# Two exchanges of rows ahead of feed-forward blocks 0 and 1, issued by two engines instead of one

## The chip, the cores and the metric

One core of one Trainium2 chip. The metric is the device time of the program in microseconds (us), the median over runs. Engines in the profile: PE is TensorE (matmul), PEld its weight load, DVE VectorE, ACT ScalarE, POOL GpSimd, SP SyncE; SPq is SyncE issuing a DMA.

## The reference

A block of a transformer with adaptive layer norm, in float32, on x of 2 x 4096 rows of 512. In short:

```python
mod = (silu(c) @ wmod).reshape(2, 6, 1, 512)      # sa, ca, ga, sb, cb, gb
h = layernorm(x) * (1 + ca) + sa
x = x + ga * attn(h)
h = layernorm(x) * (1 + cb) + sb
x = x + gb * ffn(h)                               # relu(h @ W1 + b1) @ W2 + b2, 512 -> 2048 -> 512
```

`attn` mixes each row with the one before it (six mixes), projects them by six 512 x 512 matrices (decay, k, alpha, v, r, g), runs the recurrence `state = state * decay + alpha * k * v` along the rows, normalizes `r * state` in groups of 32 columns, gates it by g and projects it by `W_out`. The gates ga and gb are kept away from zero by a minimum of 0.25.

## The kernel before, in words

The 8192 rows are 16 blocks of 512. The program has two halves, one after the other on each engine: `attention` goes through the 16 blocks and writes o to DRAM, then `feed_forward` goes through the same 16 blocks. Every float32 product is done as three products of rounded parts (`split_product`, L67 to L69: hi x hi, hi x lo, lo x hi), so each operand needs a hi part (a cast or copy) and a lo part (a subtraction, on DVE or POOL).

Each block needs its normalized rows transposed, [rows, columns] to [columns, rows]. DVE transposes within squares of 32 x 32 (`turn_rows`, L1051; `turn_blocks`, L1808), and 16 transfers of 64 KB from SBUF to SBUF, in runs of 32 numbers (128 bytes), put the squares in place: for q in 4 and j in 4, each moves group j of source partitions group q. This is the exchange: `exchange_rows` of `attention` (L423 to L431) and `turn` of `feed_forward` (L1638 to L1647). All of them are issued by SyncE. Behind it ScalarE applies scale and shift (`modulated`, L751 and L1740) into hT, and waits for all 16 transfers; DVE then makes h_hi and h_lo from hT (`split_h`, L1316 and L1318, L1815 and L1817), which TensorE needs.

Two of these exchanges stand in straight code, between the halves and in the first feed-forward block:

- That of feed-forward block 0 is issued in `sync` of `attention` (`exchange_rows(blocks, first_n)`), with the last attention block under way: first_n holds its normalized rows and takes the exchanged ones. Ahead of it on SyncE are the loads of W1; behind it are, in order, `load_w2(0)` (L501), the stores of four output tiles (`store_o`, L421), a load of x, and the loads of W2 parts 1 and 2 (they wait until the g projection has ended on TensorE). On ScalarE the order is written out by hand in `last_body`: `copy_output(j, 1)` (L781), `modulated(blocks, ...)`, `copy_output(j, 2)` and `(j, 3)`, hi part of W2 part 0 (L146), the four g outputs (L716), and then the feed-forward's first relu (L1747). `copy_output` 2 and 3 wait until the stores of tiles 0 and 1 have landed, as they use the same two slots of o_stage. On DVE, `last_body` has `use_r` (L1112), the lo part of W1 part 0 (L152), the turn of the attention result (L1119; it overwrites the source of the exchange and waits for it), `split_h`, and the group sums (L1129).
- That of feed-forward block 1 is issued by `turn(1)` as the first thing of SyncE in `feed_forward`. On ScalarE the body of block 0 has `relu(0, j)` for j from 0 to 15, then `modulated(1, c)`.

In a feed-forward block TensorE runs up(i, j), 12 matmuls, for j from 0 to 15, and down(i, j - 2), 12 matmuls, behind it from j = 2 on, then down 14 and 15. Between up and down of a chunk lie relu on ScalarE (L1747), hid_hi on DVE (L1824) and hid_lo on POOL (L1899). down(0, 0) also needs the lo part of W2 part 0, which DVE makes behind its first hid_hi (`alongside(0)`: two `group_center`, L1135, and `part_lo`, L152). TensorE's order between the halves is: g projection of the last attention block, then up(0, 0), up(0, 1), up(0, 2), down(0, 0), and so on; the output projection of the last attention block is put in ahead of up(0, 9).

The later blocks' exchanges are issued by SyncE in a loop.

Of the kernel before, what the change touches and what calls it, by code (L numbers as in the profile page):

```python
# [26 lines left out]
P = 128  # L27
# [3 lines left out]
SUB = TOK // P  # L31
HEADS = 16
GROUP = D // HEADS
RUNS = TOK // GROUP
INTER = 2048
JC = INTER // P
# [152 lines left out]
def attention(nc, ctx, x, o_out, gate_dram, mixes, w_proj, w_out, b_out, gn, cT_in, c_rows, wmod,  # L189
# [9 lines left out]
    blocks = tokens // TOK  # L199
# [7 lines left out]
    def sem(name):  # L207
        return ctx.enter_context(nc.semaphore(name))
# [7 lines left out]
    first_o, first_n = first[:, 0], first[:, 2]  # L216
# [4 lines left out]
    xt, u = x2t[:, 0], x2t[:, 1]  # L221
# [8 lines left out]
    xn = under(nc, "xn", [P, SUB, D])  # L230
# [105 lines left out]
    rows_turned = sem("rows_turned")  # L336
    rows_in = sem("rows_in")
    blocks_turned = sem("blocks_turned")
# [16 lines left out]
    QUARTERS = P // GROUP  # L355
    EXCHANGE = 16 * QUARTERS ** 2
    row_blocks = turned[:].rearrange("p c t -> p (c t)")\
# [43 lines left out]
    wmod_view = wmod.rearrange("(k p) n -> p k n", p=P)  # L401
    part_view = wmod_t.rearrange("(n p) k -> n p k", p=P)
    gate_views = [row.rearrange("o (b c p) -> p (o c) b", b=batches, p=P) for row in gate_dram]
    def sync(sp):
        def load_part(n):
            wait(sp, part_summed, batches * n)
# [13 lines left out]
            sp.wait_ge(out_copied, SUB * j + s + 1)  # L420
            sp.dma_start(o_view[SUB * j + s], o_stage[:, s % 2]).then_inc(o_stored[s % 2], 16)  # L421

        def exchange_rows(b, target=xt):  # L423

            sp.wait_ge(rows_turned, SUB * b)
            for q in range(QUARTERS):
                part = row_blocks[q * GROUP:(q + 1) * GROUP]
                for j in range(QUARTERS):
                    whole = target[j * GROUP:(j + 1) * GROUP]\
                        .rearrange("e c (s q r) -> e (c s) q r", s=SUB, r=GROUP)  # L430
                    sp.dma_start(whole[:, :, q, :], part[:, j]).then_inc(rows_in, 16)  # L431

        def body(i, parts, last_part=False):
            load_x(i + 1)
# [82 lines left out]
        load_w1(2)  # L517
        phase_done(3)
        load_w1(3)
        exchange_rows(blocks, first_n)  # L520
        phase_done(4)
        load_w2(0)
        for s in range(SUB):
# [140 lines left out]
    def scalar(act):  # L664
# [70 lines left out]
        def modulated(b, chunks):  # L735

            act.wait_ge(current_set, 2 * b + 1)
            wait(act, mix_ready, PIECES * b)
            if 0 in chunks and not (isinstance(b, int) and b == 0):
                act.activation(hT[:, :, 0:1], hT[:, :, TOK:TOK + 1], ACT.Copy,  # L740
                               scale=keep_now[:]).then_inc(carried, 1)
            for c in chunks:
                if c == 0:
                    wait(act, carried, b)
                if isinstance(b, int) and b == 0:
                    act.wait_ge(t_done, c + 1)
                    turned_x = ps[:, KC + c]
                else:
                    act.wait_ge(rows_in, EXCHANGE * b)
                    turned_x = (first_n if isinstance(b, int) and b == blocks else xt)[:, c, :]  # L750
                act.activation(hT[:, c, 1:], turned_x, ACT.Identity,  # L751
                               bias=current[:, 0, c:c + 1], scale=current[:, 1, c:c + 1])\
                   .then_inc(h_ready, 1)
# [23 lines left out]
        def copy_output(j, s):  # L777
            act.wait_ge(out_done, SUB * j + s + 1)
            act.wait_ge(silu_rows_set, 1)
            wait(act, o_stored[s % 2], 16 * (2 * j + s // 2))  # L780
            act.activation(o_stage[:, s % 2], aux(s + 1), ACT.Copy).then_inc(out_copied, 1)  # L781
# [117 lines left out]
        def last_body(i):  # L899
            j = i - 1  # L900
            pieces(i, 4, 5)
            group_square(j, 3)
            pieces(i, 5, 7)
            out_of_psum(i, 0, (0, 1))
            pieces(i, 7, 8)
            out_of_psum(i, 0, (2, 3))
            for c in range(KC - 1):
                pieces(i, 8 + c, 9 + c)
                group_affine(j, c)
            out_of_psum(i, 1, (0, 1))  # L910
            pieces(i, 11, 12)
            out_of_psum(i, 1, (2, 3))
            group_affine(j, 3)
            pieces(i, 12, 15)
            out_of_psum(i, 2, (0, 1))
            pieces(i, 15, 16)
            out_of_psum(i, 2, (2, 3))
            for n in range(16, 20):
                y_hi_chunk(j, n - 16)
                pieces(i, n, n + 1)  # L920
            act.wait_ge(first_step, 2 * SUB)
            weight_hi(act, w1_in[0], w_raw[:, 0], w_hi[:, 0], f_hi_set)
            pieces(i, 20, 23)
            for s in range(SUB):
                layer_norm(i + 1, s)
            pieces(i, 23, 24)
            out_of_psum(i, 4, (0, 1))
            copy_output(j, 0)
            out_of_psum(i, 4, (2, 3))
            weight_hi(act, w1_in[1], w_raw[:, 1], w_hi[:, 1], f_hi_set)  # L930
            copy_output(j, 1)
            modulated(blocks, range(KC))
            copy_output(j, 2)
            copy_output(j, 3)
            weight_hi(act, w2_in[0], w_raw[:, KC], w_hi[:, KC], f_hi_set)
            out_of_psum(i, 5, range(KC))
# [605 lines left out]
def feed_forward(nc, ctx, shared, x, o, out, modulation, hT, batches, seq):  # L1542
# [6 lines left out]
    blocks = tokens // TOK  # L1549
# [19 lines left out]
    xt, xn, h_hi, h_lo = shared.x2t, shared.xn, shared.h_hi, shared.h_lo  # L1569
# [25 lines left out]
    blocks_turned = sem("f_blocks_turned")  # L1595
    turned_in = sem("turned_in")
# [23 lines left out]
    hT_blocks = hT[:].rearrange("p c t -> p (c t)")[:, 0:KC * TOK]\  # L1620
        .rearrange("p (j n r) -> p j n r", j=P // GROUP, r=GROUP)
    up_bank = [ps[:, 0], ps[:, 1]]
    sums = [ps[:, 2 + s] for s in range(SUB)]

    def sync(sp):
        def load_x(b):
            sp.wait_ge(stored, 16 * (b - 1))
            sp.wait_ge(x_in, 16 * (b - 1))
            sp.dma_start(xt[:, b % 2], x_view[bass.ds(SUB * b, SUB)].rearrange("s p d -> p s d"))\
              .then_inc(x_in, 16)  # L1630

        def load_o(b):
            sp.wait_ge(out_ready, SUB * (b - 1))
            sp.wait_ge(o_in, 16 * b)
            sp.dma_start(xn[:], o_view[bass.ds(SUB * b, SUB)].rearrange("s p d -> p s d"))\
              .then_inc(o_in, 16)

        def turn(b):  # L1638


            sp.wait_ge(blocks_turned, SUB * b)
            for q in range(P // GROUP):
                part = hT_blocks[q * GROUP:(q + 1) * GROUP]
                for j in range(P // GROUP):
                    whole = xn[j * GROUP:(j + 1) * GROUP]\
                        .rearrange("e c (s q r) -> e (c s) q r", s=SUB, r=GROUP)
                    sp.dma_start(whole[:, :, q, :], part[:, j]).then_inc(turned_in, 16)  # L1647

        def store(b):
            sp.wait_ge(out_ready, SUB * (b + 1))  # L1650
            sp.dma_start(out_view[bass.ds(SUB * b, SUB)].rearrange("s p d -> p s d"), xt[:, b % 2])\
              .then_inc(stored, 16)

        turn(1)
        with sp.Fori(1, blocks - 1) as i:
            load_o(i + 1)
            store(i - 1)
            load_x(i + 1)
            turn(i + 1)
        store(blocks - 2)  # L1660
        for s in range(SUB):
            b = blocks - 1
            sp.wait_ge(out_ready, SUB * b + s + 1)
            sp.dma_start(out_view[SUB * b + s], xt[:, b % 2, s, :]).then_inc(last_stored[s], 16)
        sp.wait_ge(stored, 16 * (blocks - 1))
        for s in range(SUB):
            sp.wait_ge(last_stored[s], 16)
# [65 lines left out]
    def scalar(act, alongside):  # L1733
        def modulated(b, c):

            if c == 0:
                act.wait_ge(current_set, b)
                act.wait_ge(h_lo_set, KC * b)
                act.wait_ge(turned_in, 16 * TURNS * b)
            act.activation(hT[:, c, 1:], xn[:, c, :], ACT.Identity,  # L1740
                           bias=current[:, 0, c:c + 1], scale=current[:, 1, c:c + 1])\
               .then_inc(h_ready, 1)

        def relu(i, j):
            wait(act, hid_lo_set, JC * i + j - 1)
            act.wait_ge(up_done, JC * i + j + 1)
            act.activation(hid[:, j % 2], up_bank[j % 2], ACT.Relu, bias=b1[:, j:j + 1])\  # L1747
               .then_inc(relu_done, 1)

        def body(i, after):  # L1750
            for j in range(JC):
                relu(i, j)
                if isinstance(i, int) and i == 0:
                    alongside(j)
                    if j == JC - 1:
                        for c in range(KC):
                            modulated(1, c)
                elif after and T_AT <= j < T_AT + KC:
                    modulated(i + 1, j - T_AT)

        body(0, True)
        with act.Fori(1, blocks - 1) as i:
            body(i, True)
        body(blocks - 1, False)
# [243 lines left out]
```

## Time and profile before

| | us |
|---|---|
| median of 3 runs | 2671.43 |
| lowest to highest | 2670.51 to 2672.27 |
| the profiled execution | 2670.9 |
| its span | 2668.6 |

Busy shares of the span: PE 99%, PEld 81%, DVE 67%, ACT 42%, POOL 28%. The granted TensorE clock is at its full level in all 40 slices. All profile times are from the start of the span. A row of a timeline is one instruction, or several alike in a row (x16) with the time that they take together; what is in brackets is the idle time of the engine before it and what ended it. Issues of DMAs are shown on SPq with the time that the issue takes, not the transfer.

### The profile page before, as it was taken

To read this page: it belongs to the slowest core of one execution; us is meant where nothing else is said; L and a number is where in the kernel's file an instruction comes from. 1 tells how busy PE (TensorE), PEld (TensorE's weight loads), DVE (VectorE), ACT (ScalarE), POOL (GpSimd) and SP (SyncE) were. 2 spreads that over 40 slices of the span, in tenths; PEclk is the share of its full clock that TensorE was granted. 3 is DMA by queue.
4 is the path that set the end of the run, shared out by engine and by line. 5 is a ranking of instruction groups with operands and counts; after the bars stand their busy time and mean duration, and the time that the engine had idled before them with its cause. 6 is when DMAs were issued, how large, how long until landed. Compare 5 with 4: busy or idle time off the path is not lost.

```text
span 2668.6 us, 35461 instructions
## 1 busy us (share of the span) xinstructions
PE 2635.5 (99%) x11544; PEld 2161.2 (81%) x11544; DVE 1795.5 (67%) x2853; ACT 1119.1 (42%) x1823; POOL 744.7 (28%) x685
## 2 busy tenths in 40 slices
PE   8899999999999999998999999999999999999999
PEld 5688888888888888886878888888888888888887
DVE  7999999988999999987654445454544354445442
ACT  7667777777677776765311111111111111111111
POOL 1332112333321123322522232222222222222222
PEclk9999999999999999999999999999999999999999
DMA  5122211111121112134121221112120212022110
GB/s 197 26 49 50 51 36 43 43 45 42 47 51 51 36 43 48 44 94 126 64 75 23 56 63 47 47 31 63 47 63 16 63 50 60 16 63 59 51 32 16
DMA packets 321571, 141.87 MB, mean 53 GB/s; under 512 B 268801, under 2 KB 268929, under 8 KB 321537
## 3 DMA queue, kind: packets, MB, share of 16 engines
q1 hardware_dynamic: 321536, 141.46, 20.2%
q8 instruction: 17, 0.28, 0.1%
q14 instruction: 18, 0.14, 0.0%
HBM read 75.34 MB, written 33.57 MB: 41 GB/s over the span
## 4 chain that ended last, share of the span: by engine, by line
PE 92%; DVE 4%; ACT 1%; issue 1%; DMA 1%; SPq 0%; POOL 0%; DVEq 0%; POOLq 0%; ACTq 0%
PE ps L67 30%; PE ps L69 30%; PE ps L68 30%; DVE mixed_in L1059 1%; PE ps L601 1%; DVE w_lo L1064 1%; DMA part_tile<-in_wmod_t 0%; SPq L1647 0%; PE ps L567 0%; DVE w_lo L152 0%; DMA o<-o_stage 0%; ACT w_hi L146 0%; DVE x2t L1098 0%; DVE turned L1135 0%; DVE w_lo L1079 0%
## 5 line engine op out<-in xcount | busy, mean ns | idle before, releaser
L1899 POOL TENSOR_TENSOR hid_lo<-hid,hid_hi 128x512 fp32r<-128x512 f32 x256 | 379.8, 1484 | 991.2 <-DVE hid_hi L1824 991.2
L1747 ACT ACTIVATE hid<-ps,b 128x512 f32<-128x512 f32 x256 | 176.2, 688 | 1032.9 <-PE ps L69 1032.9
L67 PE MATMUL ps<-w_hi 128*128 128x512 f32 x1520 | 593.7, 391 | 10.5 <-DVE x2t L1090 4.3
L68 PE MATMUL ps<-w_lo,w_hi 128*128 128x512 f32 x1520 | 592.3, 390 | 0.0
L69 PE MATMUL ps<-w_hi,w_lo 128*128 128x512 f32 x1520 | 592.2, 390 | 0.0
L1824 DVE CAST hid_hi<-hid 128x512 fp32r<-128x512 f32 x256 | 109.5, 428 | 708.3 <-PE ps L69 614.8
L67 PE MATMUL ps<-h_hi,w_hi 128*128 128x512 f32 x1024 | 399.3, 390 | 6.7 <-DVE h_lo L1318 2.8
L67 PE MATMUL ps<-w_hi,hid_hi 128*128 128x512 f32 x1024 | 398.7, 389 | 2.6 <-DVE w_lo L152 2.0
L68 PE MATMUL ps<-h_lo,w_hi 128*128 128x512 f32 x1024 | 398.4, 389 | 0.0
L69 PE MATMUL ps<-h_hi,w_lo 128*128 128x512 f32 x1024 | 398.4, 389 | 0.0
L68 PE MATMUL ps<-w_lo,hid_hi 128*128 128x512 f32 x1024 | 398.4, 389 | 0.0
L69 PE MATMUL ps<-w_hi,hid_lo 128*128 128x512 f32 x1024 | 398.3, 389 | 0.0
L681 ACT ACTIVATE w_hi<-mixed_in 128x512 fp32r<-128x512 f32 x380 | 240.1, 632 | 276.1 <-PE ps L69 257.2
L67 PEld LDWEIGHTS ps<-w_hi 128*128 128x128 f32 x1520 | 285.5, 188 | 76.0 <-DVE x2t L1090 5.8
L69 PEld LDWEIGHTS ps<-w_hi,w_lo 128*128 128x128 f32 x1520 | 285.7, 188 | 59.6
L68 PEld LDWEIGHTS ps<-w_lo,w_hi 128*128 128x128 f32 x1520 | 285.7, 188 | 58.6 <-issue 0.2
L1064 DVE TENSOR_TENSOR w_lo<-mixed_in,w_hi 128x512 fp32r<-128x512 f32 x380 | 262.4, 691 | 77.2 <-ACT w_hi L681 76.6
L1059 DVE SCALAR_TENSOR_TENSOR mixed_in<-hT,unmix,mixed_in 128x512 f32<-128x512 f32 x380 | 280.2, 737 | 0.1
L673 ACT ACTIVATE mixed_in<-hT,mix 128x512 f32<-128x512 f32 x380 | 271.7, 715 | 2.3 <-DVE w_lo L1064 2.3
L1495 POOL TENSOR_TENSOR g_var<-g_sum,share 128x16 f32<-128x16 f32 x64 | 33.0, 516 | 802.5 <-DVE g_sum L1140 802.5
L67 PEld LDWEIGHTS ps<-h_hi,w_hi 128*128 128x128 f32 x1024 | 192.1, 188 | 50.0 <-DVE h_lo L1817 4.6
L67 PEld LDWEIGHTS ps<-w_hi,hid_hi 128*128 128x128 f32 x1024 | 192.3, 188 | 43.8 <-DVE w_lo L152 2.9
(135 smaller groups left out, 3406.0 us busy)
## 6 DMA issues: line engine op xcount, KB each, us to landing
x2t<-in_x SPq DMA_DIRECT2D x31, 1024.0 KB, 5.4
o<-o_stage SPq DMA_DIRECT2D x64, 256.0 KB, 2.0
x2t<-turned SPq DMA_DIRECT2D x240, 64.0 KB, 2.3
xn<-o SPq DMA_DIRECT2D x15, 1024.0 KB, 6.2
xn<-hT SPq DMA_DIRECT2D x240, 64.0 KB, 2.3
out<-x2t SPq DMA_DIRECT2D x15, 1024.0 KB, 8.0
w_raw<-in_W SPq DMA_DIRECT2D x8, 1024.0 KB, 6.0
part_tile<-in_wmod_t SPq DMA_DIRECT2D x16, 256.0 KB, 2.6
```

The costliest lines, as they stand in the source:

```text
L67: pe.matmul(acc, a_hi, b_hi, start=first, stop=False)
L68: pe.matmul(acc, a_hi, b_lo, start=False, stop=False)
L69: return pe.matmul(acc, a_lo, b_hi, start=False, stop=last)
L601: last = pe.matmul(proj_bank(o), w_raw[:, 0, k, o * P:(o + 1) * P], piece_tile(0, k), start=k == 0, stop=k == KC - 1)
L673: act.activation(piece_tile(b, n), hT[:, c, 0:TOK], ACT.Copy, scale=mix[:, n:n + 1]).then_inc(prev_scaled, 1)
L681: act.activation(in_hi[:, n % HI_RING], mixed_in[:, n % F32_RING], ACT.Copy)\
L1059: dve.scalar_tensor_tensor(made, hT[:, c, 1:1 + TOK], unmix[:, n:n + 1], made, ALU.mult, ALU.add).then_inc(mix_ready, 1)
L1064: dve.tensor_tensor(in_lo[:, n % HI_RING], mixed_in[:, n % F32_RING], in_hi[:, n % HI_RING].bitcast(F32), ALU.subtract)\
L1495: pool.tensor_tensor(g_var[:, c, :], g_sum[:, c, :], share[:], ALU.mult)\
L1747: act.activation(hid[:, j % 2], up_bank[j % 2], ACT.Relu, bias=b1[:, j:j + 1])\
L1824: dve.tensor_copy(hid_hi[:, j % 2], hid[:, j % 2]).then_inc(hid_hi_set, 1)
L1899: pool.tensor_tensor(hid_lo[:, j % 2], hid[:, j % 2], hid_hi[:, j % 2].bitcast(F32), ALU.subtract).then_inc(hid_lo_set, 1)
```

## The change

The exchange becomes a function of the engine that issues it and of the source groups q that it moves. In both places SyncE issues q = 0 and 1 (eight transfers) and ScalarE q = 2 and 3 (eight), each after the same wait for DVE's transposes; both count up the same semaphore, and the waits for all 16 stay. On ScalarE the first group stands behind `copy_output(j, 1)`, ahead of `modulated`; the second behind `relu(0, 14)`. The exchanges in loops stay with SyncE.

```diff
--- before.py
+++ after.py
@@ -401,6 +401,16 @@
     wmod_view = wmod.rearrange("(k p) n -> p k n", p=P)
     part_view = wmod_t.rearrange("(n p) k -> n p k", p=P)
     gate_views = [row.rearrange("o (b c p) -> p (o c) b", b=batches, p=P) for row in gate_dram]
+    def exchange(engine, b, target, quarters):
+
+        engine.wait_ge(rows_turned, SUB * b)
+        for q in quarters:
+            part = row_blocks[q * GROUP:(q + 1) * GROUP]
+            for j in range(QUARTERS):
+                whole = target[j * GROUP:(j + 1) * GROUP]\
+                    .rearrange("e c (s q r) -> e (c s) q r", s=SUB, r=GROUP)
+                engine.dma_start(whole[:, :, q, :], part[:, j]).then_inc(rows_in, 16)
+
     def sync(sp):
         def load_part(n):
             wait(sp, part_summed, batches * n)
@@ -420,15 +430,8 @@
             sp.wait_ge(out_copied, SUB * j + s + 1)
             sp.dma_start(o_view[SUB * j + s], o_stage[:, s % 2]).then_inc(o_stored[s % 2], 16)
 
-        def exchange_rows(b, target=xt):
-
-            sp.wait_ge(rows_turned, SUB * b)
-            for q in range(QUARTERS):
-                part = row_blocks[q * GROUP:(q + 1) * GROUP]
-                for j in range(QUARTERS):
-                    whole = target[j * GROUP:(j + 1) * GROUP]\
-                        .rearrange("e c (s q r) -> e (c s) q r", s=SUB, r=GROUP)
-                    sp.dma_start(whole[:, :, q, :], part[:, j]).then_inc(rows_in, 16)
+        def exchange_rows(b, target=xt, quarters=range(QUARTERS)):
+            exchange(sp, b, target, quarters)
 
         def body(i, parts, last_part=False):
             load_x(i + 1)
@@ -517,7 +520,7 @@
         load_w1(2)
         phase_done(3)
         load_w1(3)
-        exchange_rows(blocks, first_n)
+        exchange_rows(blocks, first_n, (0, 1))
         phase_done(4)
         load_w2(0)
         for s in range(SUB):
@@ -929,6 +932,7 @@
             out_of_psum(i, 4, (2, 3))
             weight_hi(act, w1_in[1], w_raw[:, 1], w_hi[:, 1], f_hi_set)
             copy_output(j, 1)
+            exchange(act, blocks, first_n, (2, 3))
             modulated(blocks, range(KC))
             copy_output(j, 2)
             copy_output(j, 3)
@@ -1622,6 +1626,16 @@
     up_bank = [ps[:, 0], ps[:, 1]]
     sums = [ps[:, 2 + s] for s in range(SUB)]
 
+    def exchange(engine, b, quarters):
+
+        engine.wait_ge(blocks_turned, SUB * b)
+        for q in quarters:
+            part = hT_blocks[q * GROUP:(q + 1) * GROUP]
+            for j in range(P // GROUP):
+                whole = xn[j * GROUP:(j + 1) * GROUP]\
+                    .rearrange("e c (s q r) -> e (c s) q r", s=SUB, r=GROUP)
+                engine.dma_start(whole[:, :, q, :], part[:, j]).then_inc(turned_in, 16)
+
     def sync(sp):
         def load_x(b):
             sp.wait_ge(stored, 16 * (b - 1))
@@ -1635,23 +1649,15 @@
             sp.dma_start(xn[:], o_view[bass.ds(SUB * b, SUB)].rearrange("s p d -> p s d"))\
               .then_inc(o_in, 16)
 
-        def turn(b):
-
-
-            sp.wait_ge(blocks_turned, SUB * b)
-            for q in range(P // GROUP):
-                part = hT_blocks[q * GROUP:(q + 1) * GROUP]
-                for j in range(P // GROUP):
-                    whole = xn[j * GROUP:(j + 1) * GROUP]\
-                        .rearrange("e c (s q r) -> e (c s) q r", s=SUB, r=GROUP)
-                    sp.dma_start(whole[:, :, q, :], part[:, j]).then_inc(turned_in, 16)
+        def turn(b, quarters=range(P // GROUP)):
+            exchange(sp, b, quarters)
 
         def store(b):
             sp.wait_ge(out_ready, SUB * (b + 1))
             sp.dma_start(out_view[bass.ds(SUB * b, SUB)].rearrange("s p d -> p s d"), xt[:, b % 2])\
               .then_inc(stored, 16)
 
-        turn(1)
+        turn(1, (0, 1))
         with sp.Fori(1, blocks - 1) as i:
             load_o(i + 1)
             store(i - 1)
@@ -1752,7 +1758,9 @@
                 relu(i, j)
                 if isinstance(i, int) and i == 0:
                     alongside(j)
-                    if j == JC - 1:
+                    if j == JC - 2:
+                        exchange(act, 1, (2, 3))
+                    elif j == JC - 1:
                         for c in range(KC):
                             modulated(1, c)
                 elif after and T_AT <= j < T_AT + KC:
```

## Rows read from the trace of the kernel before

**Rows 1.** The page's first lines: span, and busy time by engine.

```profile
span 2668.6 us, 35461 instructions
...
PE 2635.5 (99%) x11544; PEld 2161.2 (81%) x11544; DVE 1795.5 (67%) x2853; ACT 1119.1 (42%) x1823; POOL 744.7 (28%) x685
```

**Rows 2.** Timeline of PE: start us, length us, instruction [idle before, releaser].

```profile
1247.43 0.39 PE L69 MATMUL ps<-w_hi,w_lo 128*128 128x512 f32 x1
1250.63 0.47 PE L67 MATMUL ps<-h_hi,w_hi 128*128 128x512 f32 x1 [2.81 <-DVE h_lo L1318]
...
1263.17 0.50 PE L67 MATMUL ps<-w_hi,hid_hi 128*128 128x512 f32 x1 [1.95 <-DVE w_lo L152]
...
1350.71 0.39 PE L67 MATMUL ps<-w_hi,hid_hi 128*128 128x512 f32 x1
...
1353.20 0.39 PE L69 MATMUL ps<-w_hi,hid_lo 128*128 128x512 f32 x1
1356.14 0.50 PE L67 MATMUL ps<-h_hi,w_hi 128*128 128x512 f32 x1 [2.55 <-DVE h_lo L1817]
...
1359.33 0.50 PE L67 MATMUL ps<-h_hi,w_hi 128*128 128x512 f32 x1
```

**Rows 3.** Timeline of SP at both exchanges and a loop's; then line L431.

```profile
1233.49 11.70 SPq L431 DMA_DIRECT2D first<-turned  x16
1245.24 0.62 SPq L501 DMA_DIRECT2D w_raw<-in_W  x1
1245.90 8.27 SPq L421 DMA_DIRECT2D o<-o_stage  x4
...
1340.38 11.87 SPq L1647 DMA_DIRECT2D xn<-hT  x16
...
1501.92 10.75 SPq L1647 DMA_DIRECT2D xn<-hT  x16
...
L431 SPq DMA_DIRECT2D first<-turned x16: 612/629/1643, 1233.5 to 1244.6; - x16
```

**Rows 4.** Timeline of ACT, columns as in rows 2.

```profile
1233.26 0.61 ACT L781 ACTIVATE o_stage<-ps 128x512 f32<-128x512 f32 x1
...
1246.94 2.93 ACT L751 ACTIVATE hT<-first,current 128x512 f32<-128x512 f32 x4 [12.89 <-DMA first<-turned]
1252.60 1.21 ACT L781 ACTIVATE o_stage<-ps 128x512 f32<-128x512 f32 x2 [2.73 <-DMA o<-o_stage]
...
1257.42 0.72 ACT L1747 ACTIVATE hid<-ps,b 128x512 f32<-128x512 f32 x1
...
1340.09 0.69 ACT L1747 ACTIVATE hid<-ps,b 128x512 f32<-128x512 f32 x1 [4.75 <-PE ps L69]
...
1354.02 2.93 ACT L1740 ACTIVATE hT<-xn,f_current 128x512 f32<-128x512 f32 x4 [7.80 <-DMA xn<-hT]
```

**Rows 5.** Timeline of DVE, columns as in rows 2.

```profile
1239.28 2.29 DVE L152 TENSOR_TENSOR w_lo<-w_raw,w_hi 128x2048 fp32r<-128x2048 f32 x1
1246.95 2.49 DVE L1119 STREAM_TRANSPOSE turned<-gates 128x512 f32<-128x512 f32 x4 [5.38 <-DMA first<-turned]
...
1253.59 2.46 DVE L1129 TENSOR_REDUCE g_sum<-turned 128x16 f32<-128x512 f32 x4
1258.17 0.43 DVE L1824 CAST hid_hi<-hid 128x512 fp32r<-128x512 f32 x1 [2.13 <-ACT hid L1747]
...
1260.83 2.28 DVE L152 TENSOR_TENSOR w_lo<-w_raw,w_hi 128x2048 fp32r<-128x2048 f32 x1
...
1348.25 0.43 DVE L1824 CAST hid_hi<-hid 128x512 fp32r<-128x512 f32 x1 [5.01 <-PE ps L69]
```

**Rows 6.** Windows: stretch, length, busy of each engine, PEclk, DMA share, GB/s.

```profile
1340.40:1354.00 13.60, 13.19 (x59) 10.58 (x57) 0.85 (x2) 1.06 (x2) 2.58 (x2) 1.00 0.74 136
1501.90:1515.00 13.10, 13.10 (x60) 10.84 (x59) 0.85 (x2) 1.91 (x3) 2.58 (x2) 1.00 0.50 80
```

**Rows 7.** Timeline of POOL, columns as in rows 2.

```profile
1348.76 1.29 POOL L1899 TENSOR_TENSOR hid_lo<-hid,hid_hi 128x512 fp32r<-128x512 f32 x1 [4.15 <-DVE hid_hi L1824]
```

## The prediction

> **What bounds the kernel now.** I read the page's first part, then the idle time of TensorE in order of time, then for each stall the engines it hangs on, and last the DMA queue. TensorE is busy 2635.5 us of a span of 2668.6 us [rows 1], so a change elsewhere pays only where it closes a gap in TensorE's work. Around the two exchanges there are four gaps, and a slow first pass beside each of two of them. One block of 12 matmuls (L67 to L69) without a wait takes 2.72 us: eleven distances from start to start, 1350.71 to 1353.20, are 2.49 us, 0.227 us each [rows 2].
>
> First exchange [rows 2]: the last attention matmul starts at 1247.43, so the feed-forward block could begin at 1247.66. Its up(0,0) begins at 1250.63 and down(0,0) at 1263.17. Up to there lie 36 matmuls, 8.17 us of work, so the stage loses 1263.17 - 1247.66 - 8.17 = 7.3 us: 2.8 us ahead of up(0,0) for h_lo, about 1.1 us inside it because DVE needs 4.2 us for four chunks of h_hi and h_lo (from the end of its turn, about 1249.4, to the sums at 1253.59 [rows 5]), 1.06 us each, and TensorE uses one in 0.68 us, about 1 us for the first relu and 2.3 us for w_lo of W2. Second exchange: the last matmul of down(0,15) starts at 1353.20, up(1,0) begins at 1356.14 and its fourth chunk at 1359.33. Without a wait that chunk would start at 1353.43 + 2.04 = 1355.47: 3.9 us lost. 7.3 + 3.9 = 11.2 us is the most that these two places can give back.
>
> What they hang on: SyncE issues the first 16 transfers from 1233.49 for 11.70 us and the second 16 from 1340.38 for 11.87 us. In a loop the same 16 take 10.75 us, 0.67 us each (0.63 us plus a gap); in the straight code one issue of each group takes some 1 us more (maximum 1.64) [rows 3]. The last of the first group is issued at 1244.56, and ACT's modulation (L751) and DVE's turn (L1119) both start 2.4 us later, at 1246.94 and 1246.95 [rows 4, 5]. So the transfers come at the pace of the issue, not of the DMA engines: in the loop's exchange those are busy 0.50 of 13.1 us, 6.6 us for 16 transfers, 0.41 us each [rows 6].
>
> **The change, part by part.** Removed from SyncE: 8 of 16 issues, twice, 8 x 0.67 = 5.4 us each time. Added to ScalarE: 8 issues and a wait, twice. No row shows a DMA issued by ScalarE. Its price is bounded by the nearest rows: below by 0.61 us, the shortest issue of this form on SyncE, above by 1.64 us, the longest [rows 3]. I take 0.67 us, since the form is the same. Whether two engines issue at once is not seen either: bounded by wholly at once and wholly in turn. I take at once, as transfers of 0.41 us leave room beside issues of 0.67 us.
>
> First exchange. SyncE's first issue at 1233.49 shows that the turns have ended, and ScalarE has ended its copy at 1233.87 [rows 3, 4], so both queues start within 0.5 us. ScalarE's eighth is issued by 1239.3, SyncE's, with the long issue among them, ends at 1239.9. The DMA engines have 6.6 us of work from 1234 on, to 1240.7. I set the landing at 1242.5, 4.5 us earlier than 1246.95. Three chains follow.
>
> DVE is busy until 1241.57 with w_lo of W1 [rows 5], so a landing earlier than that would bring it nothing. From landing L its chain is 2.49 us turn, 4.2 us of h splits, 2.46 us of sums, then 4.94 us from the cast of hid_hi to the end of w_lo (1258.17 to 1263.11): L + 14.1, or 1256.6.
>
> h_lo: the first chunk is ready at L + 3.7 = 1246.2, the fourth at 1249.4; TensorE wants them at 1247.66 and 1249.70. No stall, up to L = 1242.8.
>
> ScalarE: its L751 takes 2.93 us and ends at 1245.4. Behind it stand copies 2 and 3, which wait for stores 0 and 1, and these stand on SyncE behind load_w2(0). Now store 0 is issued at 1245.90 and lets the copy go at 1252.60, 6.7 us later [rows 3, 4]. It moves by the 8 issues, to 1240.5; I add 0.4 us because the 1 MB load ahead of it now meets the tail of the exchange: copy at 1247.6, 5.0 us earlier. From copy to relu(0,0) is 4.8 us of full work (copies, w_hi of W2, g_sig): 1252.4 instead of 1257.42. This is the last of the chains: hid_hi, w_lo and down(0,0) move with relu by 5.0 us, 1263.17 to 1258.2. What is late next is again the store behind the weight load; the gain is 5.0 us, of a possible 7.3.
>
> The g projections on TensorE from 1234 to 1247.66 need nothing that ScalarE does after 1233.9, so its 5.4 us of issuing there is hidden by the wait of 12.89 us that L751 has now [rows 4]. load_w2(1) and (2) stand behind stores 2 and 3 and move with the copies. Everything up to the second exchange moves as one.
>
> Second exchange (times of before). The turns have ended at 1340.38. ScalarE has ended relu(0,14) at 1340.78 [rows 4], issues until 1346.2, or 1347.3 with a long issue among them, and only then comes to relu(0,15). Who waits: hid_hi(15) on DVE, which starts at 1348.25 because of down(0,13) [rows 5], then hid_lo on POOL, 1.29 us [rows 7], and down(0,15) at 1350.71. A relu of 0.69 us that starts by 1347.5 costs nothing. Without that cover every microsecond of delay past it would move down(0,15). The landing: two broadcast loads (f_gate, f_bias) are still in flight at 1340.4, and the DMA engines are busy 0.74 of 13.6 us, 10.0 us in all [rows 6]. Fed by two queues they can't end before 1350.4, so the DMA engines take over as bound: landing at 1350.6 instead of 1354.0. L1740, now at 1354.02 [rows 4], starts with the landing, and what follows keeps its pace; the fourth h_lo chunk's matmul moves from 1359.33 to 1355.9, 0.4 us behind what TensorE would like. Gain 3.4 us of 3.9. Behind it the sums and POOL keep the distance that they have, and the loops from block 1 on are as before.
>
> The second group of stalls lies wholly behind the first, so they add: 5.0 + 3.4 = 8.4 us. The profiled execution took 2670.9 us, its span 2668.6; 2670.9 - 8.4 = 2662.5. The median of the runs is 2671.43, 0.5 us above the profiled one, so I forecast 2663.0.
>
> The Trainium skill (DMA: Bandwidth & Descriptors, Issuing engines are not separate DMA queues) says that starting DMAs from several engines saves only the sequencer's time to start them, usually small beside the transfer; here the trace has it the other way round, 0.67 us of issue to 0.41 us of transfer. Taken by its usual case, this change would gain near nothing.
>
> **Rivals.** First, one generator in turn. If an issue of 0.63 us is mostly a unit that both engines need, 16 issues still take 11.7 us. The last landing stays at 1246.95, SyncE comes to load_w2(0) as late as now, and the first place gives nothing. At the second ScalarE is held until 1352.0: relu(0,15) to 1352.7, hid_hi 1353.1, hid_lo 1354.5, down(0,15) until 1357.2, and its fourth up(1,0) chunk at 1359.3, just where it is now. So 0 to +1 us: 2671.6. For it: shortest and median issue are 0.612 and 0.629 us [rows 3], like a fixed piece of work, not like a queue. Against: a 1 MB load with 16 times the bytes takes less, 0.62 us at most. The Trainium skill (Perfetto Trace Analysis, DMA Instruction — HWDGE (DVE, Sync)) describes this: the descriptor generator is locked for exclusive use during an issue, and the recorded duration contains the wait for the lock. No row here shows two issuers.
>
> Second, the queues overlap but the transfers get in each other's way. ScalarE's last transfers share the engines with the 1 MB load that SyncE now issues at 1239.9; at present that load stands behind all 16. If landing is 1246 rather than 1242.5, DVE's chain L + 14.1 gives 1260.1, a gain of 3.0 us; with 1.5 us at the second place 4.5 us: 2666.9.
>
> Third, slower: ScalarE pays p per issue, far over SyncE. Place: relu(0,15) behind the second group. It starts at 1340.8 + 8p, and the fourth up(1,0) chunk at 1348.1 + 8p; that passes 1359.33 from p = 1.4 us on. At the first place the landing is 1233.9 + 7p + 2.3 and DVE's chain passes 1263.17 from p = 1.84 on. With p = 2.1: 5.6 + 1.8 = 7.4 us, 2678.8. For it is only the 1.64 us issue; against it, the median of 0.63.
>
> **Chances.** Forecast 0.56 (own range 2661 to 2665.5, from a first gain of 4.0 to 6.4, the latter without a long issue, and a second of 2.0 to 3.9); transfers in the way 0.10; in turn 0.25; slow ScalarE 0.09. A change within 0.2%, 5.3 us, can't be told from none in this kernel. Faster: the forecast less its weak end, and part of the second rival: 0.57. Same: in turn, the rest of the second, and p below 2: 0.35. Slower: 0.08. The range takes in the forecast, the second rival and in turn: 2661.0 to 2672.5.
>
> **What would show it.** Right: ScalarE issues of about 0.65 us beside SyncE's of unchanged length; L751 at about 1242.5 and L1740 some 8 us earlier than 1354.0; no h_lo stall over 0.2 us at up(0,0); relu(0,0) still held by the copy behind a store. Wrong: issues of 1.2 to 1.3 us on both queues at once (in turn); landings far behind the last issue (in the way); relu(0,15) late and TensorE waiting for hid_lo at down(0,15) (slow ScalarE). A gain under 5.3 us would make the forecast wrong.

## The result, and the profile after

The changed kernel takes 2666.47 us, median of 20 runs (2664.82 to 2670.78), against 2671.40 us for the kernel before (20 runs). The ratio is 0.9983, with an interval of 0.9977 to 0.9990: faster, by 0.17% or some 5 us. That is under the 0.2% (5.3 us) below which I had thought that a change can't be told from none; with 20 runs of each kernel it can. The profiled execution took 2665.86 us with a span of 2663.6 us, 5.0 us below that of before. I had forecast 8.4 us, 5.0 at the first exchange and 3.4 at the second.

The page, first lines and queues:

```profile
span 2663.6 us, 35461 instructions
...
PE 2635.7 (99%) x11544; PEld 2161.5 (81%) x11544; DVE 1797.3 (67%) x2853; ACT 1119.0 (42%) x1823; POOL 744.4 (28%) x685
...
q1 hardware_dynamic: 313088, 140.41, 19.4%
q10 hardware_dynamic: 8448, 1.05, 0.3%
```

TensorE's busy time is the same; the 5 us are idle time that is gone. A second queue, q10, now carries 8448 packets: ScalarE's 16 transfers, 528 packets each (512 of 128 bytes, and 16 of 4 bytes, one for each DMA engine).

SyncE's and ScalarE's timelines (against [rows 3] and [rows 4]; lines have moved: both exchanges are now L412 and L1637, `modulated` is L754 and L1746, the relu L1753):

```profile
1233.52 6.83 SPq L412 DMA_DIRECT2D first<-turned  x8
1240.40 0.67 SPq L504 DMA_DIRECT2D w_raw<-in_W  x1
1241.12 10.56 SPq L431 DMA_DIRECT2D o<-o_stage  x4
...
1337.92 6.87 SPq L1637 DMA_DIRECT2D xn<-hT  x8
```

```profile
1233.53 7.12 ACTq L412 DMA_DIRECT2D first<-turned  x8
...
1244.43 2.94 ACT L754 ACTIVATE hT<-first,current 128x512 f32<-128x512 f32 x4 [3.37 <-DMA first<-turned]
1250.11 1.21 ACT L784 ACTIVATE o_stage<-ps 128x512 f32<-128x512 f32 x2 [2.75 <-DMA o<-o_stage]
...
1254.93 0.72 ACT L1753 ACTIVATE hid<-ps,b 128x512 f32<-128x512 f32 x1
...
1337.87 6.84 ACTq L1637 DMA_DIRECT2D xn<-hT  x8
1344.82 0.69 ACT L1753 ACTIVATE hid<-ps,b 128x512 f32<-128x512 f32 x1 [6.50 <-issue]
1349.02 2.94 ACT L1746 ACTIVATE hT<-xn,f_current 128x512 f32<-128x512 f32 x4 [3.52 <-DMA xn<-hT]
```

The issues of the first exchange, in ns (shortest/median/longest):

```profile
L412 SPq DMA_DIRECT2D first<-turned x8: 617/638/1808, 1233.5 to 1239.7; - x8
L412 ACTq DMA_DIRECT2D first<-turned x8: 653/773/1571, 1233.5 to 1240.0; - x8
```

Both queues begin at the same time, to 0.01 us at the first place. Eight issues take about 7 us rather than the 5.4 us that I gave them. The landings (the moments at which all 16 transfers have arrived, read where L754 and L1746 start) come 10.9 us (1233.52 to 1244.43) and 11.15 us (1337.87 to 1349.02) behind the first issue; before it was 13.5 and 13.6 us. Each landing is 2.5 us earlier. TensorE shows the same (against [rows 2]):

```profile
1248.11 0.47 PE L67 MATMUL ps<-h_hi,w_hi 128*128 128x512 f32 x1 [0.27 <-DVE h_lo L1322]
...
1255.70 0.50 PE L67 MATMUL ps<-h_hi,w_hi 128*128 128x512 f32 x1 [0.79 <-ACT hid L1753]
...
1260.67 0.50 PE L67 MATMUL ps<-w_hi,hid_hi 128*128 128x512 f32 x1 [1.96 <-DVE w_lo L152]
...
1351.15 0.50 PE L67 MATMUL ps<-h_hi,w_hi 128*128 128x512 f32 x1
...
1354.34 0.50 PE L67 MATMUL ps<-h_hi,w_hi 128*128 128x512 f32 x1
```

The last attention matmul again starts at about 1247.45. up(0,0) follows at 1248.11 instead of 1250.63, and down(0,0) at 1260.67 instead of 1263.17, 2.5 us earlier. The fourth chunk of up(1,0) starts at 1354.34 instead of 1359.33, 5.0 us earlier, another 2.5 us. What is left of the stalls is 7.3 - 2.5 = 4.8 us at the first place and 1.4 us at the second.

Why the landing is late shows in the share of time in which the DMA engines are busy, in 40 slices, and in the packets per queue. First the kernel before, 1239.5 to 1244.5 (SyncE alone), then the changed kernel, 1237.5 to 1243.5. A digit is one slice, 9 being 90% or more, and a queue's row gives packets, MB and share of the 16 engines:

```profile
DMA  8128994069870488822898506988039893178960
q1 hardware_dynamic: 3858, 0.48, 62.0%
```

```profile
DMA  9999998999999339769998998999999999934015
q1 hardware_dynamic: 2678, 0.38, 51.8%
q10 hardware_dynamic: 2868, 0.36, 47.3%
```

One queue leaves a valley behind every transfer: 3858 packets in 5.0 us, 0.68 us for the 528 packets of one transfer, the pace of the issue. With two queues there are two dips in 6 us, one at the long issue and one at the end, and 5546 packets in 6.0 us, few of them the load's. In the kernel with nothing but the exchange (e4 below) it is 4517 packets in 4.0 us, 0.47 us a transfer. That is the pace at which the engines are full, and they are full almost from the start. The landing shows the backlog too: it comes 4.4 us behind the last issue (1239.99 to 1244.43), where it was 2.4 us before.

### The profile page after: what moved, and what is told of

It is laid out like the page before. It is cut to its first block, busy times and chain, and to the rows that moved or that the text cites. A ratio compares the mean times of both kernels' runs of the same rounds, so it can differ in the third digit from the quotient of the medians.

```text
span 2663.6 us, 35461 instructions
## 1 busy us (share of the span) xinstructions
PE 2635.7 (99%) x11544; PEld 2161.5 (81%) x11544; DVE 1797.3 (67%) x2853; ACT 1119.0 (42%) x1823; POOL 744.4 (28%) x685
## 3 DMA queue, kind: packets, MB, share of 16 engines
q10 hardware_dynamic: 8448, 1.05, 0.3%
## 4 chain that ended last, share of the span: by engine, by line
PE 92%; DVE 4%; issue 1%; ACT 1%; DMA 1%; SPq 0%; POOL 0%; DVEq 0%; POOLq 0%; ACTq 0%
PE ps L67 30%; PE ps L69 30%; PE ps L68 30%; DVE mixed_in L1063 1%; DVE w_lo L1068 1%; PE ps L604 1%; PE ps L570 0%; DMA o<-o_stage 0%; DVE w_lo L152 0%; SPq L412 0%; DVE x2t L1102 0%; SPq L1637 0%; DMA xn<-hT 0%; DVE turned L1139 0%; ACT w_hi L684 0%
## 5 line engine op out<-in xcount | busy, mean ns | idle before, releaser
L1753 ACT ACTIVATE hid<-ps,b 128x512 f32<-128x512 f32 x256 | 176.2, 688 | 1033.4 <-PE ps L69 1026.9
L1068 DVE TENSOR_TENSOR w_lo<-mixed_in,w_hi 128x512 fp32r<-128x512 f32 x380 | 262.0, 689 | 77.1 <-ACT w_hi L684 76.5
```

Source lines behind the costliest of these rows:

```text
L1068: dve.tensor_tensor(in_lo[:, n % HI_RING], mixed_in[:, n % F32_RING], in_hi[:, n % HI_RING].bitcast(F32), ALU.subtract)\
```

## The experiments

Times at the first place are given from the first issue of the exchange, as the spans differ by 1 us or so ahead of it. Theory D: with two queues the DMA engines are the bound, and stretch the issues. Theory L: the weight load behind SyncE's half delays ScalarE's last transfers.

**The two places alone.** In e1 the second exchange is given back to SyncE, in e2 the first:

```diff
 e1:
-        turn(1, (0, 1))
+        turn(1)
-                    if j == JC - 2:
-                        exchange(act, 1, (2, 3))
 e2:
-        exchange_rows(blocks, first_n, (0, 1))
+        exchange_rows(blocks, first_n)
-            exchange(act, blocks, first_n, (2, 3))
```

> Split only at the first exchange; the second is issued by SyncE alone, as before. Theory D (each place gives back its own stall; the DMA engines set the size): the first place gives 2.5 us (down(0,0) near 1260.7, was 1263.17) and the second stays as before relative to it, so 2.5 us in all, L1740-to-issue distance back at 13.6 us. Rival (the gain at one place is eaten or made by the other, as the phase of the loops matters): the total differs from 2.5 us by more than 1 us.

> Split only at the second exchange. Theory D: down(0,0) at 1263.2 as before, the modulation of block 1 starts 11.1 us after the first issue instead of 13.6 us, 2.5 us in all; relu(0,15) late by 1.7 us and without a price. Rival (relu(0,15) behind ScalarE's issues costs part of it): hid_hi(15) or down(0,15) later than before.

e1: 2668.65 us, ratio 0.9989 (0.9980 to 0.9998). e2: 2670.81 us, ratio 0.9996 (0.9987 to 1.0005). The two gains, 2.9 and 0.7 us against the 2671.52 us of the kernel before beside them, add up to 3.6 us and not to 4.9, and that of e2 can't be told from none. The totals can't tell 2.5 us from 1; the stages tell it. In e1, down(0,0) comes 27.3 us behind the first issue (29.7 before, 27.15 in the changed kernel) and the second exchange takes 13.75 us, as before. In e2 the first place is as before (30.0 us, against 29.7), and ScalarE's timeline at the second is:

```profile
1349.64 0.69 ACT L1752 ACTIVATE hid<-ps,b 128x512 f32<-128x512 f32 x1 [6.76 <-issue]
1353.88 2.94 ACT L1745 ACTIVATE hT<-xn,f_current 128x512 f32<-128x512 f32 x4 [3.55 <-DMA xn<-hT]
```

The first issue was at 1342.43, so the landing takes 11.45 us. relu(0,15) starts 2 us later than TensorE would allow; hid_hi(15) is at 1350.37, 5.6 us ahead of the next block's first matmul, and TensorE runs down(0,15) without a gap. So each landing moves by itself, by 2.2 us here, and the cover that I named for the relu holds, if only just: the relu ends at 1350.33, 0.04 us ahead of hid_hi(15). In the trace of e2 TensorE's granted clock stands at 0.50 (1.2 GHz) from 1264 to 1267, right behind the stall at down(0,0), and the second exchange begins 78.8 us behind down(0,0) instead of 77.2: 1.6 us that neither the trace before nor the one after the change has, and that hide most of the gain in e2's profile. That the places add is read from the stages; the totals don't show it.

One thing differed in e1, with the same instructions at the first place as the changed kernel: the landing took 12.3 us, not 10.9, and the store behind the load landed sooner (copy 2 at 1248.98, 7.7 us behind the issue of store 0, not 9.0):

```profile
1245.81 2.93 ACT L754 ACTIVATE hT<-first,current 128x512 f32<-128x512 f32 x4 [4.59 <-DMA first<-turned]
1248.98 1.21 ACT L784 ACTIVATE o_stage<-ps 128x512 f32<-128x512 f32 x2 [0.23 <-DMA o<-o_stage]
```

down(0,0) came out within 0.2 us all the same, as another wait took over (see e10). The exchange's last packet passed at 1244.06; why the landing took until 1245.81 is open.

**The load behind the exchange.**

```diff
 e4:
         phase_done(4)
+        sp.wait_ge(rows_in, EXCHANGE * blocks)
         load_w2(0)
```

> The changed kernel, but SyncE waits for all 16 transfers before it issues the first W2 load and the stores. Theory L (the last transfers on ScalarE's queue share the DMA engines with the 1 MB load behind SyncE's half): landing moves from 1244.4 to about 1242.4 and the store lands at about 1249, 1 us earlier. Theory D (16 transfers of two queues take some 0.46 us each on the engines, load or no load, plus the long issue): landing at 1243.5 or later, the stores issued at 1244.2 land near 1251, total no better than the changed kernel.

ScalarE's timeline, and the windows of 1 us (stretch, length, busy of each engine, PEclk, DMA share, GB/s):

```profile
1234.87 7.15 ACTq L412 DMA_DIRECT2D first<-turned  x8
...
1245.62 2.93 ACT L755 ACTIVATE hT<-first,current 128x512 f32<-128x512 f32 x4 [3.20 <-DMA first<-turned]
1251.96 1.23 ACT L785 ACTIVATE o_stage<-ps 128x512 f32<-128x512 f32 x2 [3.40 <-DMA o<-o_stage]
```

```profile
1236.90:1237.90 1.00, 1.00 (x6) 0.82 (x5) 1.00 (x2) 0.00 (x0) 0.00 (x0) 1.00 0.99 140
...
1240.90:1241.90 1.00, 1.00 (x6) 0.85 (x5) 1.00 (x1) 0.00 (x0) 0.00 (x0) 1.00 0.79 110
...
1242.90:1243.90 1.00, 1.00 (x6) 0.82 (x5) 0.04 (x1) 0.00 (x0) 0.00 (x0) 1.00 1.21 141
1243.90:1244.90 1.00, 1.00 (x6) 0.84 (x5) 0.00 (x0) 0.00 (x0) 0.00 (x0) 1.00 0.19 12
1244.90:1245.90 1.00, 1.00 (x6) 0.81 (x6) 0.27 (x1) 0.28 (x1) 0.00 (x0) 1.00 0.01 2
```

The landing takes 10.76 us without the load and 10.9 with it (11.0 in e8), so theory L doesn't hold for these; for the 12.3 us of e1 it isn't settled. The engines are at 1.0 or so from two microseconds behind the first issue to 1243.9, but for the 0.79 where both queues stopped at the long issue. Then a few packets are left (0.19, 0.01), and the last of them counts: 1.7 us from the end of the full stretch to the landing. The last packets are a single engine's: from 1244.5 to 1245.2 queue q10 has 33 packets, a sixteenth of one transfer's 528, and nothing else moves until the landing. From the last packet to the landing it is then 0.6 us, as in the kernel before (0.5 us). The store behind the load lands in 5.9 us here (1246.02 to 1251.96), against 6.7 before and 9.0 in the changed kernel: what is queued behind a backlog pays for it. But it starts 3.6 us later than in the changed kernel, and the total, 2668.53 us, ratio 0.9986 (0.9977 to 0.9995), gains nothing on the change.

**ScalarE's own price.**

```diff
 e6:
-        exchange_rows(blocks, first_n, (0, 1))
+        sp.wait_ge(rows_in, EXCHANGE * blocks)
-            exchange(act, blocks, first_n, (2, 3))
+            exchange(act, blocks, first_n, range(QUARTERS))
```

> The first exchange is issued wholly by ScalarE, SyncE waits for its landing and issues nothing beside it. Tells ScalarE's own price per issue. Theory D (issues are stretched by full DMA engines, not by ScalarE): 0.65 to 0.70 us each start to start, 16 in about 11.7 us with one long issue among them, landing near 1247. Rival (a ScalarE issue is dearer by itself): 0.8 to 0.9 us each, landing near 1249 or later.

```profile
1233.42 12.32 ACTq L412 DMA_DIRECT2D first<-turned  x16
...
1247.49 2.93 ACT L754 ACTIVATE hT<-first,current 128x512 f32<-128x512 f32 x4 [1.34 <-DMA first<-turned]
```

14 of the 15 distances from issue to issue are 0.67 to 0.76 us, most of them 0.68; one is 2.08 us. Landing is 14.1 us behind the first issue, 0.6 us more than SyncE needs, most of it in the longer long issue. So ScalarE pays what SyncE pays, and the 0.77 us median (up to 0.92 us, and the long one) that it shows in the changed kernel comes with two queues and full engines. The single run took 2671.71 us, as the kernel before.

**Another division.** 12 transfers on SyncE, 4 on ScalarE, at both places (`(0, 1, 2)` and `(3,)`):

> The changed kernel with 12 transfers on SyncE and 4 on ScalarE at both places. Theory D (with two queues the engines take 0.46 us a transfer, and a backlog is built up only while both issue): 4 pairs at 0.75 us, 8 single issues at 0.67 us, a long issue: landing about 11.5 us behind the first issue, only 0.6 us behind the half split, and relu(0,15) not late at all. Rival (landing goes with the number of issues on the longer queue alone): 12 x 0.67 + 1 + 2.4 = 11.5 us against 8 x 0.67 + 1 + 2.4 = 8.8 us for the half split, which the changed kernel already missed by 2 us; so a landing above 12 us would show that the stretch isn't that of full engines.

```profile
1233.75 2.95 ACTq L412 DMA_DIRECT2D first<-turned  x4
...
1244.73 2.94 ACT L754 ACTIVATE hT<-first,current 128x512 f32<-128x512 f32 x4 [7.62 <-DMA first<-turned]
```

Landing 11.0 us behind the first issue, and 11.5 us at the second place: the same as 8 and 8, to 0.1 and 0.35 us, with four transfers less on ScalarE. My estimate was 11.5 us by either account. With 12 issues SyncE's pace still sets it (the landing is 2.3 us behind its last issue at 1242.42); with 8 that would be 8.8 us and is 10.9, where the full engines set it. The two bounds meet at 11 us. It was run once, 2668.66 us.

**What stands in the way of the store.**

```diff
 e3:
+        store_o(blocks - 2, 0)
+        store_o(blocks - 2, 1)
         phase_done(4)
         load_w2(0)
-        for s in range(SUB):
+        for s in range(2, SUB):
             store_o(blocks - 2, s)
```

> The changed kernel with the stores of output tiles 0 and 1 ahead of the 1 MB load of W2 part 0 on SyncE, not behind it. If the store behind the load holds ScalarE at the first place (as the trace of the changed kernel reads): copy 2 starts right behind L754, near 1247.4 instead of 1250.1, relu(0,0) about 1 us earlier (the hi part of W2 then waits for its load), down(0,0) near 1259.5 instead of 1260.7, 1 to 1.5 us in all. Rival (the landing of the exchange is the limit there): relu(0,0) moves, down(0,0) doesn't.

```profile
1245.70 2.94 ACT L756 ACTIVATE hT<-first,current 128x512 f32<-128x512 f32 x4 [3.36 <-DMA first<-turned]
1248.55 1.05 ACT L786 ACTIVATE o_stage<-ps 128x512 f32<-128x512 f32 x2
...
1254.81 0.71 ACT L1755 ACTIVATE hid<-ps,b 128x512 f32<-128x512 f32 x1
```

Copy 2 now starts right behind `modulated`, and down(0,0) comes 25.9 us behind the first issue instead of 27.15: 1.2 us, as expected. The total, 2666.65 us with a before of 2672.18 beside it, is a ratio of 0.9979 (0.9970 to 0.9988), which can't be told from that of the change.

**The broadcast loads ahead of the second exchange.** e8 is the changed kernel, e7 the kernel before, both with f_gate and f_bias loaded behind SyncE's part of the exchange instead of ahead of it:

```diff
 e8, e7:
-        sp.wait_ge(gates_out, 3 * 16 * batches)
-        sp.dma_start(f_gate[:]...).then_inc(f_rows_in, 16)
-        sp.dma_start(f_bias[:]...).then_inc(f_rows_in, 16)
...
         turn(1, (0, 1))
+        load_f_rows()
```

> The changed kernel with the two broadcast loads of feed-forward rows (f_gate, f_bias) issued behind SyncE's half of the second exchange, not ahead of it. Theory D (with two queues the DMA engines are the bound): issues of the second exchange go back towards 0.7 us and the modulation of block 1 starts 9.5 to 10 us after the first issue instead of 11.1 us; up to 1.4 us in all. Rival (issues stretched by something else than full engines): still 11 us.

> The kernel before (SyncE alone) with the same move of the two broadcast loads. Theory D: with one queue the pace is that of the issue, so the distance from first issue to the modulation of block 1 is 13.0 to 13.6 us as before; the loads cost nothing there. Rival: it falls by as much as in e8.

```profile
1340.15 6.46 ACTq L1641 DMA_DIRECT2D xn<-hT  x8
...
1350.96 2.94 ACT L1751 ACTIVATE hT<-xn,f_current 128x512 f32<-128x512 f32 x4 [3.56 <-DMA xn<-hT]
```

In e8 the distance is 10.8 us, not 9.5 to 10: the loads cost 0.3 us, far less than their share of the engines. In e7 it is 12.5 us (1341.71 to 1354.19) instead of 13.6, so here my theory was wrong the other way: with one queue the loads cost 1.1 us, as the long issue of 1.8 us inside the second exchange, which is gone in e7. So that long issue comes with these loads. The floor of 10.8 us stands without them, though: 10.8 us at the second place in e8, and 10.8 us at the first in e4, which has no load beside the exchange. e8 took 2666.01 us, ratio 0.9978 (0.9968 to 0.9987), which can't be told from the change; the single run of e7 took 2671.04 us.

**Both, and one step more.** e9 is e8 with e3's order of stores. e10 also takes the g outputs ahead of the hi part of W2 part 0 on ScalarE.

> The changed kernel with both moves, stores ahead of the load and rows behind the exchange. If the two limits are independent: the sum of both gains, 2 to 3 us below the changed kernel. Rival: the later landing of the rows makes DVE wait for them ahead of the sums of block 0 and takes the second gain back.

> As e9 (stores ahead of the load, rows behind the exchange), and ScalarE takes the four g outputs ahead of the hi part of W2 part 0, whose load is what it waits for there. If that load is the last limit: relu(0,0) 1 to 2 us earlier than in e9, down(0,0) near 1258 (then DVE's chain from the landing, L + 14.1, ends last), total 1 us below e9. Rival: w_hi comes later and DVE's w_lo with it, so down(0,0) stays at 1259.2 or moves back.

e9: 2664.33 us in 7 runs, ratio 0.9970 (0.9959 to 0.9982), where I had expected 2 to 3 us below the change. Its span is 2661.8 us, 1.8 us below the change, and the stages give 1.4 and 0.3 us of that. It is the fastest that was run, and beats the kernel before clearly; its interval and that of the change overlap. ScalarE's timeline shows what is last now, the load of W2 part 0:

```profile
1244.40 2.94 ACT L760 ACTIVATE hT<-first,current 128x512 f32<-128x512 f32 x4 [3.25 <-DMA first<-turned]
1247.24 1.05 ACT L790 ACTIVATE o_stage<-ps 128x512 f32<-128x512 f32 x2
1249.69 1.91 ACT L146 ACTIVATE w_hi<-w_raw 128x2048 fp32r<-128x2048 f32 x1 [1.40 <-DMA w_raw<-in_W]
1251.51 2.04 ACT L725 ACTIVATE g_sig<-ps 128x512 f32<-128x512 f32 x4
1253.42 0.71 ACT L1760 ACTIVATE hid<-ps,b 128x512 f32<-128x512 f32 x1
```

e10 removes that 1.4 us wait and gains nothing (2665.39 us, ratio 0.9976, 0.9966 to 0.9985): down(0,0) is at 1259.24, e9's was at 1259.16. Its w_lo ends at 1257.07, 2 us ahead of the matmul. Late is hid_lo(0) on POOL (time of one in ns, start), while DVE goes on without a gap. Below it are DVE's rows, of e9 for comparison and then of e10:

```profile
L1914 POOL TENSOR_TENSOR hid_lo<-hid,hid_hi x1: 5390/5390/5390, 1253.7 to 1253.7; 128x512 fp32r<-128x512 f32 x1
```

```profile
1254.51 2.40 DVE L1145 SCALAR_TENSOR_TENSOR turned<-g_sum,turned 128x512 f32<-128x512 f32 x2
```

```profile
1250.88 2.46 DVE L1139 TENSOR_REDUCE g_sum<-turned 128x16 f32<-128x512 f32 x4
1253.26 0.41 DVE L1839 CAST hid_hi<-hid 128x512 fp32r<-128x512 f32 x1
1253.59 1.28 DVE L1145 SCALAR_TENSOR_TENSOR turned<-g_sum,turned 128x512 f32<-128x512 f32 x2
1254.79 2.28 DVE L152 TENSOR_TENSOR w_lo<-w_raw,w_hi 128x2048 fp32r<-128x2048 f32 x1
```

hid_lo takes 5.39 us instead of 1.68. In e9 and the changed kernel the cast of hid_hi stood behind an idle moment of DVE, POOL's instruction came in beside it, and the two instructions behind the cast (L1145, L1139 in the changed kernel) took 2.40 us; here they take 1.28 us, and POOL ends only at 1259.1, inside DVE's run, which goes on without a gap to 1260.3. e1 shows the same (5.39 us), and that is the wait that took over there. The Trainium skill (SBUF — State Buffer, SBUF: two separate sides) says that VectorE, with two inputs from SBUF, and a GpSimd instruction that reads SBUF take a shared pair of ports by an exclusive lock, for a whole instruction. These rows agree that one of the two waits, though POOL's 5.39 us stretch over several of DVE's instructions, not one; what delays POOL was not tested apart.

## Why the prediction was right and where it was off

- **The direction, the places and the way of the gain** were right: transfers at the pace of SyncE's issue, a second issuer beside it, stalls of TensorE that shrink. At the first place the stall that shrinks is the one ahead of up(0,0), 2.81 to 0.27 us; the waits for relu and w_lo keep their 0.8 and 1.95 us. The range held, but it was wide: 2661.0 to 2672.5 us takes in the kernel before as well. The size did not come out: 4.9 us where I had 8.4, and both terms of the sum were too large (5.0 and 3.4 us, 2.5 and 2.5 measured).
- **"I take at once"** was right: both queues start their issues side by side, each at 0.65 to 0.85 us, in the first three microseconds. The rival of one generator in turn falls. The Trainium skill (Perfetto Trace Analysis, DMA Instruction — HWDGE (DVE, Sync)) has the generator locked during an issue; if so, then not for the whole of these 0.68 us, as two engines each keep that pace at once.
- **The sequencer's time.** The Trainium skill (DMA: Bandwidth & Descriptors, Issuing engines are not separate DMA queues) has the issue as the only thing that is saved. The runs agree: the landing came 2.5 us earlier at each place, which is within the issue time above the engines' pace, 16 x (0.68 - 0.47) = 3.4 us.
- **"I take 0.67 us, since the form is the same"** was right for ScalarE alone (0.68 us, e6) and wrong for both together: 8 issues took 7.1 us on ScalarE and 6.8 us on SyncE instead of 5.4 (6.4 with the long issue).
- **The step that failed: "The DMA engines have 6.6 us of work from 1234 on, to 1240.7. I set the landing at 1242.5."** I took busy time of the engines under one queue as the time that they need. They were full at 0.47 us a transfer, not 0.41, which is 7.5 us for 16 and not 6.6. Both queues stopped at the same long issue, and the last engine's packets came 1 us behind the others'. Landing at 1244.4, 2.5 us earlier instead of 4.5. So the engines were the bound at the first place too, not only at the second, where I had seen it.
- **"I add 0.4 us because the 1 MB load ahead of it now meets the tail"** is the term that cost the first place its gain: the store took 9.0 us instead of 6.7, 2.3 us more. This was the last of the chains, as I had said: copy 2 at 1250.11 instead of 1252.60, 2.5 us earlier and not 5.0, and relu(0,0) and down(0,0) with it. The late landing alone would have let down(0,0) go at 1244.4 + 14.1 = 1258.5 by my own chain; it went at 1260.67. e3, with the stores ahead of the load, gave back 1.2 us of that. That landing and gain both come to 2.5 us at this place is chance; that both fell short has one cause, the engines full.
- **"No stall, up to L = 1242.8"** failed with the landing: up(0,0) starts at 1248.11 with 0.27 us idle ahead of it, where my mark was 0.2.
- **Second exchange:** landing 11.15 us behind the first issue where I had 10.2 (1340.4 to 1350.6), gain 2.5 us instead of 3.4. I had given 0.2 us from the end of the engines' work to the landing. From 1347.9 to 1348.9 no packet is under way on any queue, and the landing comes at 1349.02, 1.15 us behind the last packet (0.55 us in the kernel before); why it takes that long is open. relu(0,15) was late by 1.8 us and cost nothing, as said: hid_hi(15) starts at 1345.80, 2.5 us earlier like everything else.
- **The outcome was that of the second rival**, 2666.9 us at a chance of 0.10: queues that overlap, transfers in each other's way. Its sum was right by luck: 3.0 and 1.5 us priced, 2.5 and 2.5 measured, the landing at 1246 priced, at 1244.4 measured. Its mechanism was right only in part: transfers do get in each other's way, but the landing is as late without the load (e4). I had written that a gain under 5.3 us would make the forecast wrong, and 4.9 is under it; 0.57 on faster by over 0.2% was too much: a row that shows one queue bounds what two can do only from one side.

The last packets at the first place are one engine's share (e4). What fits is the packet of the instruction queue (q8), 16 KB, which holds one engine for 0.92 us in the changed kernel (1237.33 to 1238.25) and in e4 (1238.68 to 1239.60): an engine that loses 0.9 us while all are full ends about 1 us late, and one with time to spare catches up. In the kernel before and in e11, whose engines are not full to the end, the last 1.5% of the exchange's packets pass within 0.2 us; in the changed kernel and in e4 they take 1.1 us, and in the second exchange of both, which has no such packet, 0.3 us. That it is the same engine isn't shown, as the trace doesn't name engines.

## What to carry to other kernels

A second issuing engine helps where transfers come at the pace of their issue, and only down to the pace at which the DMA engines are full; read that pace from a stretch where they are full, not from busy time under one queue. Past that point a quarter of the transfers moved gives what a half gives (one trace, e11). And what stands behind the split transfers on the faster queue meets the backlog: put a small store that somebody waits for ahead of the large load.

## What the runs showed of the hardware that I had not expected

- In all twelve kernels the long issue of the first exchange starts within 0.2 us of the only packet of the instruction queue (q8) in that stretch, wherever that is: at 1236.7 before, 1237.3 after, 1238.0 in e1, 1238.7 in e4, 1236.3 in e6. With two queues both have a long issue, and both issue again within 0.01 us of each other (1239.04 after, 1240.40 in e4), so something that they share stands still. Whether the instruction packet is the cause wasn't tried.
- The same transfers take 13.5, 10.9 and 11.0 us with 0, 8 and 4 of 16 on a second queue, and 14.1 us with all 16 on ScalarE's.
- A POOL instruction of 1.68 us takes 5.39 us when DVE's run behind a cast starts without an idle moment ahead (e1, e10).
- In six of the twelve traces (e2, e4, e6, e7, e8, e11) TensorE's granted clock stands at 0.50 (1.2 GHz) for some 3 us right behind the stalls at the first place, and the second exchange begins 78.8 us behind down(0,0); in the other six it begins 77.1 to 77.2 us behind it. So 1.6 us between two single traces need not be the change. The traces before and after are both of the second kind.
